# Gated states entered by TensorE on even steps, and unmasked attentions reordered

## The edit

Even steps g from 8 on no longer form udt times B on VectorE. TensorE turns udt (tokens on the partitions), ScalarE copies it to SBUF, VectorE scales an identity by the turned B (a diagonal of 128x128 for each half of the tokens), and TensorE multiplies the two into a PSUM bank that the scan reads. The decay of even steps moves to SBUF, so that four decay buffers exist instead of three. The rows of B for steps 1 and 3 are spread by TensorE and copied by ScalarE instead of coming by DMA; the order of transfers and the pieces of B and C change. At the start of the layer one absolute value moves from ScalarE to VectorE, the gate is made in two halves, and products are reordered. In the unmasked attentions, TensorE's values lag by three pairs instead of two, the shifts are turned after pairs 1, 3 and 5 instead of 0, 2 and 4 (the first one ahead of the last early scores, with less filling work), and the centring product comes after the loop. Declarations of the new buffers and semaphores are left out below.

```diff
@@ -927,28 +927,43 @@
...
-            for p in range(1, LEAD):
+            for p in range(1, LEAD - 1):
                 for side in range(2):
                     keep_warm(K, FILL, 7)
                     scores(p, side)
-            keep_warm(K, 2 * FILL, 7)
-            turn_shifts(0)
             keep_warm(K, FILL, 7)
+            scores(LEAD - 1, 0)
+            if masked:
+                keep_warm(K, FILL, 7)
+                scores(LEAD - 1, 1)
+                keep_warm(K, 2 * FILL, 7)
+                turn_shifts(0)
+            else:
+                turn_shifts(0)
+                scores(LEAD - 1, 1)
+            keep_warm(K, FILL, 7)
+
+
+            behind, turn_after = (2, (0, 2, 4)) if masked else (3, (1, 3, 5))
             for p in range(NP):
                 if p + LEAD < NP:
                     scores(p + LEAD, 0)
                 shifted(p)
                 if p + LEAD < NP:
                     scores(p + LEAD, 1)
-                if p >= 2:
-                    values((p - 2) // 2, p % 2)
-                if p % 2 == 0 and p // 2 + 1 < NQ:
-                    turn_shifts(p // 2 + 1)
-                if p == NP - 2:
+                if p >= behind:
+                    values((p - behind) // 2, (p - behind) % 2)
+                if p in turn_after:
+                    turn_shifts(turn_after.index(p) + 1)
+                if masked and p == NP - 2:
                     pe.wait_ge(max_done, 2 * NP - 1)
                     centre_tokens(K, scores_bank[0])
-                if p == NP - 1:
-                    sums(0)
+            if not masked:
+                values(NQ - 2, 1)
+            sums(0)
+            if not masked:
+                pe.wait_ge(max_done, 2 * NP - 1)
+                centre_tokens(K, scores_bank[0])
             for c in range(2):
                 values(NQ - 1, c)
             sums(1)
@@ -1333,13 +1348,19 @@
...
-    a_bank, r_bank, y_bank = K.bank[0:2] + K.bank[7:8], K.bank[4:6], K.bank[6]
-    NA, NR = len(a_bank), len(r_bank)
-    B_bank = {g: K.bank[2 + g // 4 % 2][:, g // 2 % 2 * T:(g // 2 % 2 + 1) * T] for g in range(0, G, 2)}
-    B_PIECES, C_PIECES = [(0, 2), (2, 8), (8, 16)], [(0, 4), (4, 10), (10, 16), (16, 24), (24, 32)]
+
+    a_bank, r_bank, y_bank, enter_bank, turn_bank = K.bank[0:2], K.bank[4:6], K.bank[6], K.bank[2:4], K.bank[7]
+    NA, NR = 4, len(r_bank)
+
+    BY_PE = 8
+    B_bank = {g: K.bank[2 + g // 4 % 2][:, g // 2 % 2 * T:(g // 2 % 2 + 1) * T] for g in range(0, BY_PE, 2)}
+    by_pe = range(BY_PE, G, 2)
+
+    FIRST_ODD = (1, 3)
+    B_PIECES, C_PIECES = [(2, 8), (8, 16)], [(0, 2), (2, 6), (6, 10), (10, 16), (16, 24), (24, 32)]
...
+            a_even = sb("a_even", [P, 2, WIDE])
...
+            udtT, B_T = sb("udtT", [P, 2, NC, DC * P]), sb("B_T", [P, 2, NC, D_STATE])
+            diagonal = sb("diagonal", [P, 2, NC, P])
...
-            entering = lambda g: w[:, g % 2, g // 2 % 2]
+            entering = lambda g: enter_bank[g // 2 % 2][:].rearrange("p (c s) -> p c s", c=DC) if g in by_pe else \
+                w[:, g % 2, g // 2 % 2]
+            a_of = lambda g: a_bank[g // 2 % 2][:] if g % 2 else a_even[:, g // 2 % 2]
...
-            U = {(0, first): 1, (0, last): 2, (1, last): 3, (1, first): 4}
+            U = {(0, first): 1, (0, last): 2, (1, first): 3, (1, last): 4}
...
+                C_piece(0)
+                C_piece(1)
                 B_piece(0)
-                C_piece(0)
                 sp.wait_ge(xdbl_taken, 2)
                 sp.dma_start(BC_rows[1, 0:D_STATE], xdbl[1][0:D_STATE]).then_inc(stored[1], 16)
-                B_piece(1)
-                C_piece(1)
                 sp.wait_ge(rows_turned, 1)
                 sp.dma_start(BC_rows[1, D_STATE:], turned_rows[D_STATE:]).then_inc(stored[1], 16)
                 C_piece(2)
+                C_piece(3)
                 sp.wait_ge(stored[1], 32)
-                B_piece(2)
-                C_piece(3)
+                B_piece(1)
                 C_piece(4)
+                C_piece(5)
...
@@ -1459,15 +1492,61 @@
                                                 xdbl[d][2 * D_STATE:], start=True, stop=True)
                     done.then_inc(steps_done, 1)
+                def spread_row(bank, n, d):
+                    return nc.tensor.matmul(bank, ident[0:2 * D_STATE, n:n + 1].to_broadcast([2 * D_STATE, P]),
+                                            xdbl[d][0:2 * D_STATE], start=True, stop=True)
+
                 def spread_B(pair):
                     if pair >= 2:
                         pe.wait_ge(even_entered, 2 * (pair - 1))
                     for g in (4 * pair, 4 * pair + 2):
                         d, n = steps[g]
-                        done = nc.tensor.matmul(B_bank[g], ident[0:2 * D_STATE, n:n + 1].to_broadcast([2 * D_STATE, P]),
-                                                xdbl[d][0:2 * D_STATE], start=True, stop=True)
+                        done = spread_row(B_bank[g], n, d)
                     done.then_inc(B_done, 1)
+
+                def turn_B():
+                    pe.wait_ge(xdbl_taken, 2)
+                    for d in range(2):
+                        for t in range(NC):
+                            at = (d * NC + t) * D_STATE
+                            done = nc.tensor.matmul(turn_bank[:, T + at:T + at + D_STATE],
+                                                    xdbl[d][0:D_STATE, t * P:(t + 1) * P], ident[0:D_STATE, 0:D_STATE],
+                                                    start=True, stop=True, skip_group_check=True)
+                    done.then_inc(B_turned, 1)
+
+                def turn_inputs(d):
+                    if d == 0:
+                        pe.wait_ge(B_T_taken, 1)
+                    else:
+                        pe.wait_ge(udtT_taken, 1)
+                    pe.wait_ge(udt_ready, d + 1)
+                    for t in range(NC):
+                        for c in range(DC):
+                            at = (t * DC + c) * P
+                            done = nc.tensor.transpose(turn_bank[:, at:at + P], udt[d][:, c, t * P:(t + 1) * P], ident)
+                    done.then_inc(udt_turned, 1)
+
+                def enter(g):
+                    d, n = steps[g]
+                    h = (g - BY_PE) // 2
+                    if h < 2:
+                        pe.wait_ge(even_entered, 2 * (h + 1))
+                    else:
+                        pe.wait_ge(state_done, g - 3)
+                    pe.wait_ge(udtT_taken, d + 1)
+                    pe.wait_ge(diagonal_ready, h + 1)
+                    for c in range(DC):
+                        for t in range(NC):
+                            at = c * T + t * P
+                            done = nc.tensor.matmul(enter_bank[g // 2 % 2][:, at:at + P], udtT[:, d, t, c * P:(c + 1) * P],
+                                                    diagonal[:, g // 2 % 2, t], start=True, stop=True,
+                                                    skip_group_check=True)
+                    done.then_inc(entered_by_pe, 1)
+
+                def gate_product(c):
+                    nc.tensor.matmul(gate_bank[c][:, 0:T], W("in_proj")[:, (DC + c) * P:(DC + c + 1) * P],
+                                     x[:], start=True, stop=True).then_inc(gate_done, 1)
...
@@ -1478,27 +1557,33 @@
...
-                for c in range(DC):
-                    done = nc.tensor.matmul(gate_bank[:, c * T:(c + 1) * T], W("in_proj")[:, (DC + c) * P:(DC + c + 1) * P],
-                                            x[:], start=True, stop=True)
-                done.then_inc(gate_done, 1)
+                gate_product(0)
                 pe.wait_ge(u_done, U[0, first])
                 pe.wait_ge(taps_ready, D_CONV)
                 taps(1, turned_taps, u[0][:, first])
                 pe.wait_ge(halved, 2)
                 x_proj(0)
+                gate_product(1)
                 step_inputs(0)
+                x_proj(1)
+                for i, g in enumerate(FIRST_ODD):
+                    done = spread_row(y_bank[:, i * T:(i + 1) * T], g, 0)
+                done.then_inc(first_odd_done, 1)
                 spread_B(0)
-                x_proj(1)
+                pe.wait_ge(gate_taken, 1)
+                step_inputs(1)
+                turn_B()
                 spread_B(1)
-                step_inputs(1)
+                pe.wait_ge(first_odd_taken, 1)
                 for c in range(DC):
                     for side in range(2):
                         nc.tensor.matmul(y_bank[:, c * T:(c + 1) * T], skip[:, side, c], u[side][:, c],
                                          start=(side == 0 and c == 0), stop=False, skip_group_check=True)
                 for g in range(G + 3):
-                    if g % 4 == 0 and 4 <= g < G - 4:
-                        spread_B(g // 4 + 1)
+                    if g in (5, D_STATE - 5):
+                        turn_inputs(0 if g == 5 else 1)
+                    if g + 1 in by_pe:
+                        enter(g + 1)
```

(82 more changed lines are left out.)

## What the kernel has to compute

```python
def _selective_scan(u, dt, A, B, C, D, reverse=False):
    dA = jnp.einsum('bld,dn->bldn', dt, A)
    dB_u = jnp.einsum('bld,bld,bln->bldn', dt, u, B)
    ...
    dA_cum = jnp.exp(jnp.flip(jnp.cumsum(jnp.flip(dA_shift, 1), 1), 1))
    xs = jnp.cumsum(dB_u * dA_cum, 1) / (dA_cum + 1e-12)
    y = jnp.einsum('bldn,bln->bld', xs, C)
```

## Where the time went without the edit

| what | value |
|---|---|
| median of 3 runs | 448.34 us |
| profiled execution, its own time | 447.41 us |
| span from first to last instruction, slowest core (core 4) | 445.6 us |
| spans of the other cores | 440.2 to 443.2 us |
| busy share PE / DVE / ACT / POOL | 78 / 59 / 57 / 33% |
| the gated layer's scans: first start, last start | 88.7 us, 155.1 us |
| in 106 to 116 us: DVE / ACT / POOL / PE busy | 10.00 / 9.22 / 9.89 / 8.12 us |
| last exponentials of the two unmasked attentions, start | 328.5 us, 369.5 us |

### One profiled run, no edit

How to read it: one execution, slowest core, us unless ns; L and a number is a source line. 1 busy time by engine, 2 the same in 40 slices (tenths; PEclk the granted TensorE clock), 3 DMA queues, 4 the chain that set the end, 5 groups by cost and what they waited for, 6 DMA issues and landing times. The chain is left out here.

```text
span 445.6 us, 7624 instructions; the slowest of 8 cores (440.2 to 445.6 us)
## 1 busy us (share of the span) xinstructions
PE 348.7 (78%) x2583; PEld 212.3 (48%) x2583; DVE 262.4 (59%) x642; ACT 252.4 (57%) x648; POOL 146.8 (33%) x287
## 2 busy tenths in 40 slices
PE   5979866919778678777877887867977886997984
PEld 4547644603223144346555435545436443765663
DVE  1456244589999937927655945655812652844652
ACT  1367113888899835866413785343653474654554
POOL 0286021549999941310101223701220140310210
PEclk9989996966888899999999899998999899999999
DMA  7630003296800003003106002010005000500000
GB/s 198 181 122 1 1 8 106 32 165 176 276 1 0 0 0 146 1 0 120 60 1 227 1 3 67 1 31 3 1 1 195 1 3 0 197 1 0 3 0 9
DMA packets 6711, 26.08 MB, mean 59 GB/s; under 512 B 592, under 2 KB 3472, under 8 KB 5648
## 3 DMA queue, kind: packets, MB, share of 16 engines
q1 hardware_dynamic: 6672, 25.59, 19.2%
HBM read 25.44 MB, written 0.15 MB: 57 GB/s over the span
## 5 line engine op out<-in xcount | busy, mean ns | idle before, releaser
L1474 PE MATMUL bank<-L_attn_z,const 128*128 128x512 f32 x64 | 42.8, 781 | 21.0 <-POOL L_attn_z L1725 20.8
L241 PE MATMUL bank<-minus_rows,ident_bf 128*128 128x256 bf16 x320 | 49.5, 283 | 3.0 <-PEq L154 1.0
L1725 POOL TENSOR_TENSOR L_attn_z<-L_attn_z,L_attn_C 128x512 f32<-128x512 f32 x32 | 40.4, 1269 | 6.5 <-DVE L_attn_z L1648 6.4
L1639 DVE TENSOR_TENSOR_SCAN L_attn_state<-bank,L_attn_w 128x512 f32<-128x512 f32 x32 | 38.8, 1212 | 1.9 <-POOL L_attn_w L1692 1.9
L1550 ACT ACTIVATE bank<-L_attn_after_dt,L_attn_half_guard,L_attn_A 128x256 f32<-128x256 f32 x64 | 33.6, 555 | 7.1 <-DVE L_attn_z L1648 5.8
L241 PEld LDWEIGHTS bank<-minus_rows,ident_bf 128*128 128x128 bf16 x320 | 28.7, 101 | 17.2 <-issue 13.0
L1474 PEld LDWEIGHTS bank<-L_attn_z,const 128*128 128x128 f32 x64 | 12.2, 228 | 47.4 <-POOL L_attn_z L1725 42.8
L987 ACT ACTIVATE L_xattn_core_probs<-bank 128x512 f32<-128x512 f32 x48 | 26.0, 593 | 5.4 <-PE bank L895 5.0
L1539 ACT ACTIVATE bank<-L_attn_dt,L_attn_A 128x255 f32<-128x255 f32 x64 | 27.4, 457 | 0.0
L1062 DVE CUSTOM_DVE_ANT_0 L_xattn_core_logits<-bank,mask 128x256 f32<-128x256 f32 x64 | 23.1, 419 | 2.0 <-PE bank L863 2.0
L863 PE MATMUL bank<-L_xattn_core_rows 64*128 64x256 bf16 x96 | 19.1, 280 | 4.4 <-ACT L_xattn_core_rows L970 2.0
(11 more groups left out here) (518 smaller groups left out, 852.8 us busy)
## 6 DMA issues: line engine op xcount, KB each, us to landing
weights<-in_pack_L_ffn SPq DMA_DIRECT2D x2, 2118.5 KB, 9.0
weights<-in_pack_L_ffn SPq DMA_DIRECT2D x1, 2472.0 KB, 10.1
L_attn_C<-L_attn_BC_rows SPq DMA_DIRECT2D x2, 1024.0 KB, 16.6
weights<-in_pack_L_ffn SPq DMA_DIRECT2D x1, 1543.0 KB, 7.9
weights<-in_pack_L_attn SPq DMA_DIRECT2D x2, 768.0 KB, 9.4
L_attn_C<-L_attn_BC_rows SPq DMA_DIRECT2D x2, 768.0 KB, 15.3
weights<-in_pack_L_attn SPq DMA_DIRECT2D x1, 1289.5 KB, 7.0
weights<-in_pack_L_xattn SPq DMA_DIRECT2D x1, 1088.0 KB, 11.3
```

Source lines behind the costliest of these rows:

```text
L241: K.nc.tensor.matmul(K.bank[bank][:, 0:2 * P], K.ident_bf, K.minus_rows[:].rearrange("p t c -> p (t c)"), start=True, stop=True, skip_grou ...
L1474: nc.tensor.matmul(y_bank[:], ident, flat(z[:, g % NS]), start=False, stop=(g == G - 1), skip_group_check=True).then_inc(summed, 1)
L1639: nc.vector.tensor_tensor_scan(flat(state[:, g % NS])[:, ::turn], a_bank[g % NA][:, ::turn], flat(entering(g))[:, ::turn], 0.0, ALU.mult, ...
L1725: nc.gpsimd.tensor_tensor(z[:, g % NS], z[:, g % NS], wide(C[:, g]), ALU.mult).then_inc(weighted, 1)
```

## A guess before measuring

VectorE was taken to bound the gated layer. From 448.34 us, 2.0 (steady part), 0.9 (start) and 0.2 (unmasked attentions) were subtracted, giving about 445.2 us, shaded to 445.5 us; range 443.0 to 448.3 us.

## Measured

Slower: a run takes 2.9% more time than it did.

The changed kernel takes 461.51 us (median of 4 runs, 460.15 to 462.99) against 448.2 us for the kernel before in the same measurement. The ratio is 1.0288, interval 1.0255 to 1.0322. The profiled execution took 462.99 us, its span is 461.1 us on the slowest core (core 4); the others span 454.7 to 459.9 us.

What follows compares the result with a forecast made beforehand.

Steps and rivals of the forecast that it cites:

- VectorE binds the layer; 8.0 us of products leave it: Gated layer, steady part: VectorE is the bound, and moving 12 products of 664 ns off it saves 8.0 us.
- The diagonals cost 0.24 us each, 5.8 us in all: Gated layer, steady part: 24 added 128x128 diagonals put 5.8 us back on VectorE, leaving 2.2 us less there.
- The start gains 0.9 us: Layer start: the 1.91 us wait for B by DMA goes; new ScalarE copies lose 1 us; gain 0.9 us.
- The unmasked attentions gain 0.1 us each: Two unmasked attentions: centring product and first shifts stop delaying exponentials, later shifts cost some; 0.1 us gained in each.
- ScalarE comes close behind: Gated layer, steady part: ScalarE's 5.8 us of waiting shrinks by two 0.57 us copies, allowing up to 4.7 us gain.
- TensorE does not hold up the scans: Gated layer, steady part: TensorE gets more work but has gaps and is asked ahead of need; no wait expected.
- The strongest way to the other side: Start and attentions: ScalarE's waits cost 1.9 us, late shifts some 0.8 us per exponential group; about 449.7 us; slower given 0.14.

## Afterwards

### Why the prediction was wrong

The forecast was 3 us faster, 445.5 us; measured was 461.51 us against 448.2 us, 13 us slower. The main cause: the 24 scalings of the 128x128 identity that the change puts on VectorE read and write SBUF and wait for whatever GpSimd instruction is under way. Such a scaling took 871 ns on the average; two of them come in every pair of steps from 8 on. Each two held VectorE, the engine that binds this layer, for 1.52 us (1.9 us the first two times), 19 us in all, against 7 us of products taken off it. With twenty of the 24 left out the kernel took 448.69 us, the time of the kernel before (450.61 us on that chip) within the interval (ratio 0.9934 to 1.004).

**VectorE binds the layer; 8.0 us of products leave it: right, nearly.** VectorE has no idle time from step 8 on, in either kernel. The products of 664 ns overlap their neighbours and were worth 0.59 us each in spacing, 7.1 us for twelve.

**The diagonals cost 0.24 us each, 5.8 us in all: this step failed.** The number came from four products of two 128x128 tiles (0.96 us for the four), at a place where GpSimd ran only short instructions (0.72 us for two), and was carried to a place where GpSimd is busy 9.89 of 10 us with products of 1.27 us. As work it is about right: with the identity of sixteen scalings put into PSUM, a scaling cost 0.25 us in spacing beside the same GpSimd products (326 ns each, late pairs of steps 3.94 us instead of 4.96). From SBUF it took 0.87 us. Added alone to the kernel before, 24 unread scalings lengthened the scans by 14.3 us from SBUF and by 6.2 us from PSUM. With GpSimd's products for the odd steps from 9 on left out, the mean fell to 400 ns though source and target were still SBUF, and the kernel took 450.18 us (one run). With the same scalings moved to ScalarE they took 387 ns beside the same GpSimd work, and the kernel 451.58 us, 1.0038 of the one before (0.9991 to 1.0086).

The Trainium skill, on the page "SBUF — State Buffer", section "Who interferes with whom", says that VectorE and GpSimd share a pair of SBUF ports, that a `tensor_scalar` in a two-port mode takes it for the whole instruction and whoever comes second waits, and that outside those modes a VectorE instruction with at most one SBUF input does not contend. These traces agree: scalings from SBUF took up to 1309 ns in the changed kernel, the sixteen from PSUM 318 to 334 ns. No run shows the mode itself.

The second of two scalings can wait a second time. In the changed kernel the first starts at 122.86 us and is over 0.37 us later, just after GpSimd's product with C ends at 123.15; GpSimd's next product starts at 123.11 and ends at 124.38, and the second scaling, which takes 1.30 us, ends at 124.46. Where GpSimd had no next product ready (the unread scalings from SBUF in the kernel before, and the run without GpSimd's odd products), the second took 0.27 us.

**The decay in SBUF: not in the sum at all.** The change puts the decay of even steps into SBUF. In steps 0 to 6 the input of an even scan still lies in SBUF too. Such a scan and GpSimd's instructions hold each other up as well. The timeline of the changed kernel, 98 to 110 us:

```profile
102.60 1.80 DVE L1752 TENSOR_TENSOR_SCAN L_attn_state<-L_attn_a_even,L_attn_w 128x512 f32<-128x512 f32 x1
103.27 2.19 POOL L1813 TENSOR_TENSOR L_attn_w<-L_attn_B_odd,L_attn_udt 128x512 f32<-128x512 f32 x1
...
105.49 1.22 DVE L1752 TENSOR_TENSOR_SCAN L_attn_state<-bank,L_attn_w 128x512 f32<-128x512 f32 x1 [0.52 <-POOL L_attn_w L1813]
```

The scan took 1.80 instead of 1.21 us, GpSimd's product 2.19 instead of 1.27, and the next scan waited 0.52 us for it. From the fifth scan to the ninth the stretch grew by 4.4 us; the scalings of steps 8 and 10 (3.8) less one product (0.6) explain 3.2, which leaves 1.2 us for this. That is what the timeline shows: from the scan of step 3 to that of step 5 it is 5.20 us instead of 4.02, before the first scaling of a diagonal, and 5.21 us in the run where ScalarE makes the diagonals. No run put the decay back alone, so the cause is read from the rows and not tested. The Trainium skill, on the page "SBUF — State Buffer", section "Who interferes with whom", has it that a VectorE instruction with two SBUF inputs contends with a GpSimd instruction that reads SBUF; the 1.80 and 2.19 us fit it.

**The start gains 0.9 us: not seen.** The wait of 1.91 us for B by transfer is gone, but the loss set against it was put at 1 us and took all of it in this trace. ScalarE waits for TensorE's turned B ahead of the first decay, and the first scan waits for that decay (changed kernel, 74 to 103 us):

```profile
90.88 0.22 ACT L1663 ACTIVATE L_attn_B_T<-bank 128x64 f32<-128x64 f32 x1 [2.26 <-PE bank L1513]
...
92.08 1.23 DVE L1752 TENSOR_TENSOR_SCAN L_attn_state<-L_attn_a_even,L_attn_w 128x512 f32<-128x512 f32 x1 [1.83 <-ACT L_attn_a_even L1625]
```

From the layer's input to the third scan it took 22.25 us, 22.27 before; four further traces with this start took 21.93 to 22.21, and two further ones with the old start 21.45 and 22.42, so no gain can be read. In three of these four the first scan waited only 0.65 us for its decay, but, with both inputs in SBUF beside GpSimd's products, it took 2.2 us instead of 1.23.

**The unmasked attentions gain 0.1 us each: right in kind, put too small.** Each is 0.33 us shorter, read from the traces (18.45 to 18.48 us in the three traces with the old order, 18.14 to 18.29 in the five with the new one); no run timed this part alone.

**ScalarE comes close behind: right, but GpSimd was overlooked.** With the diagonals made on ScalarE, it is the bound in the late pairs of steps, at 4.14 us. With twenty of the scalings left out, late pairs stop at 3.69 us, which GpSimd fills with its three products of 1.23 us. And even where a diagonal costs 0.25 us, the exchange on VectorE is worth only 0.59 - 0.50 = 0.09 us a pair (3.94 against 4.02 us).

**TensorE does not hold up the scans: right.** No scan of the changed kernel waits for it, but for the first one, by way of ScalarE as said above.

**The strongest way to the other side** was given as 449.7 us, through ScalarE's new waits at the start and late shifts in the attentions. It named the wait at the start rightly; the attentions lost nothing, and VectorE's waits for GpSimd were not in it.

### What to carry to other kernels

Before moving small VectorE instructions into a stretch, look at what GpSimd does there: a scaling that reads and writes SBUF, however small, can cost up to a GpSimd instruction (here 1.27 us), and of two in a row the second can pay again if GpSimd has its next instruction ready. The profile shows this as a longer instruction with no idle time before it, so a list of waits does not name GpSimd. Price an instruction by a row of the same form, the same memories and the same company; the size alone gave 0.24 us where 0.87 us was paid. If such work is needed beside a busy GpSimd, let it read its tile from PSUM or give it to ScalarE, as both worked here, and check what the engine behind the bound allows before counting on the gain.

### What the runs showed of the hardware

- A VectorE scaling of 128x128 in fp32 from SBUF to SBUF beside a busy GpSimd took 369 to 1305 ns; from PSUM to SBUF 318 to 334 ns in the same execution. With GpSimd's odd products left out the mean from SBUF was 400 ns.
- A scaling from SBUF that GpSimd did not hold up took 273 to 277 ns, in two runs; all those from PSUM took 318 to 336 ns. So without company the form from SBUF is the faster one.
- GpSimd is held up too: its products of 1.27 us took 2.05 to 2.19 us beside three scans of the changed kernel with both inputs in SBUF, two of which took their usual 1.21 us; beside scans with one input in PSUM a product kept 1.27 us.
- The scan of 128x512 with one input in SBUF took 1203 ns where that is the decay and 1207 ns where it is what enters the state (means).
- In the changed kernel ScalarE wrote the decay into SBUF in 492 ns and into PSUM in 457 ns (128x255, means).
